# An attention and feed-forward block on eight cores: eight places for the opening's split weights, four raw buffers, late high parts on ScalarE, and new orders of work

## The diff under test

- The split weights of the opening get eight places: four in `tiles`, four in the half of `ht_parts` that the transposed input of the last two groups fills later. GpSimd makes all 16 low parts and five of the high parts; VectorE makes none of either (before: three high and two low parts). GpSimd's first split waits for the core's own normalised rows.
- Three temporaries of the normalisation's Newton steps go to PSUM.
- The value and output weights (the late tiles) get four raw buffers instead of two. The subtraction of the last channel becomes a step of its own (`v`), and 12 of the 16 late high parts move from GpSimd to ScalarE. The loads move in SyncE's order: three more late loads stand before the last unit's totals, and the load of the inverses stands two late loads earlier.
- The last product of the second half of the rows has a bank of its own and no longer waits for the first half's result.
- The transposes of a constant: 31 become 28, then 24, 8, 8 and 40 become 2, 8, 8 and 24.
- All five orders are new.

```diff
-RAWS = 2
+RAWS = 4
 STAGED = 7
-TILE_SLOTS = 4
+TILE_SLOTS = 8
+LATE_SLOTS = 4
 HEAD_SLOTS = 4
 SUM_ROW = DM - 1
-SCRATCH = 8192
-WARM_UP = 31
-WARM_MORE = [24, 8, 8, 40]
+SCRATCH = 2048
+WARM_UP = 28
+WARM_MORE = [2, 8, 8, 24]
 
...
-HI_ON = "AAAAAADAAADAAADA"
-LO_ON = "PPPPPPPPDPPPPDPP"
+LATE_HI_ON = "PPPPAAAAAAAAAAAA"
+LATE_HI_ON_ACT = [(n,) for n in range(len(LATE)) if LATE_HI_ON[n] == "A"]
+HI_ON = "AAAAAAPAAPAAPAAP"
 HI_ON_ACT = [(n,) for n in range(len(TILES)) if HI_ON[n] == "A"]
-HI_ON_DVE = [(n,) for n in range(len(TILES)) if HI_ON[n] == "D"]
-LO_ON_DVE = [(n,) for n in range(len(TILES)) if LO_ON[n] == "D"]
-LO_ON_POOL = [(n,) for n in range(len(TILES)) if LO_ON[n] == "P"]
+LOW_ON = "DDDDDDDD"
+LOW_ON_POOL = [(k,) for k in range(PAIRS) if LOW_ON[k] == "P"]
+LOW_ON_DVE = [(k,) for k in range(PAIRS) if LOW_ON[k] == "D"]
...
+POOL_KINDS = {"W": [(n,) for n in range(len(TILES))], "h": [(g,) for g in range(GROUPS)], "b": [()], "v": ALL_PAIRS, "X": [(n,) for n in range(len(LATE))], "A": LOW_ON_POOL}
+
+PE_ORDER = ("ioiiqquuquuquuquuquuqxxuuquuuuxxSSSSSSSSSStSmxSSxSSxSSxSVStVSmVSSVSSVSVVVtSSSSVSVSmVVSVVSVVSSSVVtSSS"
+            "mVVSVStSVVVSSSSVVSSVVmVVSSVSSSSVVtVmVVSSSVVVVSSSSVVVVVSSSSSSSSSVVtVmVVVVVVSSwVVVVVVVtVVVmVVVVVVVrVba"
+            "rabaaaapppappapppppppppppizfzf")
+ACT_ORDER = ("dGGoGGGqGquuquGuGdquuGqGuuhquuGdqGuxxuquhuuuxxCCCCdCCCjChCCxChCxCECxCHEHCEHExECHCEECHCHEEECHEHCHCHEH"
+             "CcHCEsCEcEECHCEHECCHEHCCHHHEEHCHCECsccEECCEHCCHEEHEHHCCEHHcsCECHcECECHCHEECHEHEECECCHEHHCCEHHHECCHsc"
+             "HEcECCEECHcEsHHECcHHEHCHECECHCCHCCECCEHHEHCEHEEEHCHEHcscEEHEHHCHEEHEHEXEHXXCHECEHHEEHEHEHXHHXkXsccsc"
+             "cbwXbXaaaXXaXaaaXaDDzz")
+DVE_ORDER = ("nloqqunuquuqluuquunquuqluuqYuxxuuuxxMMnMMnMMMMltMMMxMBMBBxMMBxBMLMMLLBBtBMeLBeLMMBMLBLLBBLMBBMxLMBMB"
+             "ececMtMLMLLBBMLLBMBLMLBBLLLMBMMMcctMLBMMLBrBMLLBMBLBLtBMcMLBBcBMMBMLBLLLBMeBrBLMLMMMLeBLMMMLLrtBBLBc"
+             "McBBMLMLBBLcBMLMceLLLrBBMMBLLLLBMBMMLMrMMeMBMMtLLBLBLBeBBBBBBLccLMLBLBrLLLLBBMLBBLLBtLLBLBLLLLcrcccr"
+             "aaAAaaAaAaAAawAaAyZZZZZRZRZZyZZRZZRZRRZZZRZRZRRff")
+POOL_ORDER = ("WWWWWWWWWWWWWWWWvbXhhvhvhvXvXXvvXvXXXXXXXXXXX")
...
         uc_lo = sb("uc_lo", [P, DC, UNITS, COLS], F32R)
         logits = sb("logits", [P, SLOTS, COLS])
         parts = sb("parts", [P, PARTS, 2, COLS], F32R)
-        tiles = sb("tiles", [P, TILE_SLOTS, 2, COLS], F32R)
+        tiles = sb("tiles", [P, LATE_SLOTS, 2, COLS], F32R)
 
...
         def tile_parts(t):
 
             kind, k = t
-            at = TILE_NO[t] % TILE_SLOTS if t in TILE_NO else None
-            if at is not None:
-                return tiles[:, at, :, :]
-            if kind == "v" and k < TILE_SLOTS:
+            if t in TILE_NO:
+                at = TILE_NO[t] % TILE_SLOTS
+                if at < LATE_SLOTS:
+                    return tiles[:, at, :, :]
+                c, half = divmod(at - LATE_SLOTS, 2)
+                return ht_parts[:, :, c, SEQ // 2 + half * COLS:SEQ // 2 + (half + 1) * COLS]
+            if kind == "v" and k < LATE_SLOTS:
                 return tiles[:, k, :, :]
             if kind == "o" and k >= PAIRS // 2:
                 return parts[:, k - PAIRS // 2, :, :]
-            at = k - TILE_SLOTS if kind == "v" else k + PAIRS - TILE_SLOTS
+            at = k - LATE_SLOTS if kind == "v" else k + PAIRS - LATE_SLOTS
             return ht_parts[:, :, :, :].rearrange("p s c n -> p (s c n)")[:, at * 2 * COLS:(at + 1) * 2 * COLS].rearrange("p (s n) -> p s n", s=2)
...
         product = ps("product", [P, DC, COLS])
         max_rows = ps("max_rows", [P, COLS])
         shared = ps("shared", [P, 2, COLS])
+
+        heron_std, heron_first, heron_half = laid(max_rows[:, :], *[(2 * GROUP,)] * 3)
 
         own_loaded = sem("own_loaded")
...
-
         def tile_there(eng, n):
 
             eng.wait_ge(staged_loaded[n % STAGED], 16 * (n // STAGED + 1))
             if n >= TILE_SLOTS:
                 eng.wait_ge(front_filled, tile_used(TILES[n - TILE_SLOTS]))
 
-        def hi_there(eng, n):
-
-            eng.wait_ge(act_hi_done if HI_ON[n] == "A" else dve_hi_done, no_of(n, HI_ON, HI_ON[n]))
+        def raw_there(eng, n):
+
+            kind, k = LATE[n]
+            if kind == "v":
+                eng.wait_ge(base_taken, DC * (k + 1))
+            else:
+                eng.wait_ge(raw_loaded[n % RAWS], 16 * (n // RAWS + 1))
+
+        def late_there(eng, n):
+
+            if n == 0:
+                eng.wait_ge(front_filled, len(FRONT))
+            if n == LATE_SLOTS:
+                eng.wait_ge(scored, len(ALL_FILLS))
+            if LATE[n] == ("o", PAIRS // 2):
+                eng.wait_ge(pv_done, len(ALL_FILLS))
 
         def split(eng, n):
 
-            eng.wait_ge(pool_split if LO_ON[n] == "P" else dve_split, no_of(n, LO_ON, LO_ON[n]))
+            eng.wait_ge(tile_split, n + 1)
+
+        def head_lo(eng, k):
+
...
             n = k % HEAD_BANKS
             return product[:, n, :] if n < DC else score[:, HEAD_BANKS - 1 - n, :]
 
-        def end_bank(b):
-            return product[:, b, 0:DM]
+        def end_bank(r, b):
+            return product[:, b, 0:DM] if r == 0 else score[:, b, 0:DM]
 
         def quant_bank(r):
...
             sp.dma_start(wf_rows[:, :, :], w_ffn).then_inc(ffn_loaded, 16)
-            for n in range(TILE_SLOTS + 1):
+            for n in range(LATE_SLOTS + 1):
                 load_late(n)
-            for v in range(MOVED):
+            for v in range(MOVED - 1):
                 move_totals(v)
-            for n in range(TILE_SLOTS + 1, PAIRS + TILE_SLOTS + RAWS):
+            for n in range(LATE_SLOTS + 1, LATE_SLOTS + RAWS):
+                load_late(n)
+            move_totals(MOVED - 1)
+            for n in range(LATE_SLOTS + RAWS, PAIRS + RAWS):
                 load_late(n)
             sp.wait_ge(inverse_out, 16 * MOVED)
             sp.wait_ge(lo_done, inverse_room)
             sp.dma_start(inv[:, 1:1 + MOVED, :].rearrange("p u n -> p (u n)"),
                          inverse_rows.rearrange("(a u) n -> a (u n)", a=1).broadcast_to([P, MOVED * COLS])).then_inc(inverse_in, 16)
-            for n in range(PAIRS + TILE_SLOTS + RAWS, len(LATE)):
+            for n in range(PAIRS + RAWS, len(LATE)):
                 load_late(n)
             for r in range(HALVES):
                 sp.wait_ge(result_done, r + 1)
...
-                hi_there(pool, n)
-                low(staged[:, n % STAGED, :], tile_parts(TILES[n]), pool_split)
+                src, both = staged[:, n % STAGED, :], tile_parts(TILES[n])
+                if n == 0:
+                    pool.wait_ge(h_done, 1)
+                if HI_ON[n] == "A":
+                    pool.wait_ge(act_hi_done, HI_ON[:n + 1].count("A"))
+                else:
+                    tile_there(pool, n)
+                    pool.tensor_scalar(both[:, 0, :], src, 1.0, 1.0, ALU.mult, ALU.mult).then_inc(pool_hi_done, 1)
+                    pool.wait_ge(pool_hi_done, HI_ON[:n + 1].count("P"))
+                low(src, both, tile_split)
+
+            def last_channel(k):
+
+                n = LATE_NO["v", k]
+                src = raw[:, n % RAWS, :]
+                pool.wait_ge(raw_loaded[n % RAWS], 16 * (n // RAWS + 1))
+                pool.wait_ge(base_loaded, 16 * (k + 1))
+                for c in range(DC):
+                    cols = src[0:P - c, c * 2 * P:(c + 1) * 2 * P]
+                    pool.tensor_tensor(cols, cols, base[0:P - c, :], ALU.subtract).then_inc(base_taken, 1)
 
             def late(n):
 
-                kind, k = LATE[n]
                 src, both = raw[:, n % RAWS, :], tile_parts(LATE[n])
-                pool.wait_ge(raw_loaded[n % RAWS], 16 * (n // RAWS + 1))
-                if kind == "v":
-                    pool.wait_ge(base_loaded, 16 * (k + 1))
-
-                    for c in range(DC):
-                        cols = src[0:P - c, c * 2 * P:(c + 1) * 2 * P]
-                        pool.tensor_tensor(cols, cols, base[0:P - c, :], ALU.subtract).then_inc(base_taken, 1)
-                    pool.wait_ge(base_taken, 2 * k + 2)
-                if n == 0:
-                    pool.wait_ge(front_filled, len(FRONT))
-                if n == TILE_SLOTS:
-                    pool.wait_ge(scored, len(ALL_FILLS))
-                if (kind, k) == ("o", PAIRS // 2):
-                    pool.wait_ge(pv_done, len(ALL_FILLS))
-                pool.tensor_scalar(both[:, 0, :], src, 1.0, 1.0, ALU.mult, ALU.mult).then_inc(late_hi_done, 1)
-                pool.wait_ge(late_hi_done, n + 1)
+                if LATE_HI_ON[n] == "A":
+                    pool.wait_ge(late_act_hi_done, LATE_HI_ON[:n + 1].count("A"))
+                else:
+                    raw_there(pool, n)
+                    late_there(pool, n)
+                    pool.tensor_scalar(both[:, 0, :], src, 1.0, 1.0, ALU.mult, ALU.mult).then_inc(late_hi_done, 1)
+                    pool.wait_ge(late_hi_done, LATE_HI_ON[:n + 1].count("P"))
```

(62 more changed lines are left out.)

13 lines of the change are left out of this document (1 added, 12 removed).

## What the kernel has to compute

```python
# HEADS = 16, head size 128
def attention(x, w_q, b_q, w_k, b_k, w_v, b_v, w_o, b_o):
    q, k, v = ((x @ w + b).reshape(1, 2048, 16, 128) for w, b in ((w_q, b_q), (w_k, b_k), (w_v, b_v)))
    logits = einsum('bthd,bThd->bhtT', q, k) * rsqrt(128)
    logits = logits - 1e10 * (1 - causal_mask)
    attn = einsum('bhtT,bThd->bthd', softmax(logits), v).reshape(1, 2048, 2048)
    return attn @ w_o + b_o

def ffn(x, weight):            # both in blocks of 128, rounded to fp8 e4m3 and back
    return quant_dequant(x) @ quant_dequant(weight).T

x = x + attention(layernorm(x), ...)
x = x + ffn(layernorm(x), ffn_weight)
```

## Baseline

| | us |
|---|---|
| device time, median of 3 runs | 301.4 (300.17 to 301.69) |
| device time of the profiled execution | 300.99 |
| its span on the slowest core | 299.5 |

### One profiled run, no edit

How to read it: one execution, slowest core, us unless ns; L and a number is a source line. 1 busy time by engine, 2 the same in 40 slices (tenths; PEclk the granted TensorE clock), 3 DMA queues, 4 the chain that set the end, 5 groups by cost and what they waited for, 6 DMA issues and landing times.

```text
span 299.5 us, 5382 instructions; the slowest of 8 cores (297.0 to 299.5 us)
## 1 busy us (share of the span) xinstructions
PE 273.1 (91%) x1491; PEld 234.2 (78%) x1491; DVE 225.9 (75%) x435; ACT 173.4 (58%) x335; POOL 81.1 (27%) x81
## 2 busy tenths in 40 slices
PE   7987597999989999999999999999994999899992
PEld 7987595777868888878888888888873887789891
DVE  3189989869987889769857778979178996629584
ACT  3388574697735777457656655967144865616200
POOL 2475273389552000000000000000007458625000
PEclk9999797999999999999999999999997799999998
DMA  6778500220230000000000000000002333470001
GB/s 160 230 176 180 191 0 0 54 56 1 58 75 28 1 2 1 0 4 0 1 3 0 2 0 3 1 1 1 2 9 49 58 81 85 159 215 2 0 2 36
DMA packets 9257, 14.43 MB, mean 48 GB/s; under 512 B 2822, under 2 KB 4230, under 8 KB 9100
## 3 DMA queue, kind: packets, MB, share of 16 engines
q1 hardware_dynamic: 9228, 14.08, 18.6%
HBM read 13.79 MB, written 0.29 MB: 47 GB/s over the span
## 4 chain that ended last, share of the span: by engine, by line
PE 59%; DVE 13%; DMA 10%; issue 8%; POOL 4%; ACT 3%; SPq 1%; DVEq 1%; POOLq 0%; ACTq 0%
PE score L575 28%; PE product L575 22%; DMA raw<-w_v 5%; DMA logits<-inverse_rows 3%; PE shared L575 3%; PE max_rows L791 2%; DMA raw<-w_o 2%; POOL raw L532 2%; PE max_rows L784 1%; POOL ht_parts L515 1%; DVE parts L1073 1%; DVE largest L1053 1%; ACT h_parts L897 1%; DVE parts L1019 1%; DVE uc_lo L945 1%
## 5 line engine op out<-in xcount | busy, mean ns | idle before, releaser
L575 PE MATMUL score<-uc_hi,ht_parts 128*128 128x512 f32 (+1 forms) x304 | 97.3, 383 | 3.3 <-DVE uc_lo L945 1.9
L575 PE MATMUL product<-parts,h_parts 128*128 128x512 f32 (+1 forms) x420 | 99.2, 386 | 0.8 <-DVE parts L1073 0.6
L575 PEld LDWEIGHTS product<-parts,h_parts 128*128 128x128 f32 x420 | 77.0, 191 | 16.6 <-issue 1.8
L575 PEld LDWEIGHTS score<-uc_hi,ht_parts 128*128 128x128 f32 x304 | 56.8, 190 | 15.3 <-issue 5.1
L863 ACT ACTIVATE logits<-score 128x512 f32<-128x512 f32 x72 | 40.8, 572 | 33.1 <-DVE largest L1053 18.0
L575 PE MATMUL score<-uc_lo,ht_parts 128*128 128x512 f32 (+1 forms) x152 | 57.4, 378 | 0.0
L1053 DVE TENSOR_TENSOR largest<-score,largest 128x512 f32<-128x512 f32 (+1 forms) x64 | 41.9, 655 | 20.4 <-PE score L575 16.5
L1073 DVE TENSOR_TENSOR parts<-logits,parts 128x512 fp32r<-128x512 f32 x72 | 52.4, 743 | 4.6 <-ACT parts L875 4.3
L868 ACT ACTIVATE logits<-logits 128x512 f32<-128x512 f32 x72 | 42.1, 602 | 15.6 <-DVE logits L1067 15.4
L1067 DVE TENSOR_TENSOR logits<-logits,max_rows 128x512 f32<-128x512 f32 x72 | 45.2, 649 | 4.7 <-PE max_rows L663 3.8
L875 ACT ACTIVATE parts<-logits 128x512 fp32r<-128x512 f32 x72 | 42.3, 602 | 8.8 <-PE product L575 7.7
(11 more groups left out here) (145 smaller groups left out, 312.7 us busy)
## 6 DMA issues: line engine op xcount, KB each, us to landing
logits<-w_q SPq DMA_DIRECT2D x8, 256.0 KB, 5.0
logits<-w_k SPq DMA_DIRECT2D x8, 256.0 KB, 4.9
logits<-x SPq DMA_DIRECT2D x4, 512.0 KB, 8.4
raw<-w_v SPq DMA_DIRECT2D x8, 256.0 KB, 5.3
raw<-w_o SPq DMA_DIRECT2D x8, 256.0 KB, 3.2
logits<-inverse_rows SPq DMA_DIRECT2D x1, 1536.0 KB, 9.9
base<-w_v_last SPq DMA_DIRECT2D x8, 128.0 KB, 4.6
y<-x_own SPq DMA_DIRECT2D x1, 256.0 KB, 2.6
```

The lines of the kernel that those rows point to most:

```text
L575: mm = pe.matmul(dst, lhs[a], rhs[b], start=start and i == 0, stop=stop and i == 2)
```

## Forecast, written ahead of the run

TensorE was taken as the bound, busy for 273 of 299.5 us. Gains of 2.5 + 3 + 1.5 + 4 + 0.5 = 11.5 us, less 3 us given back, led to 293 us, range 288 to 299.5.

## Timing with the edit

The edit saved 6.7% of the run time.

| | before | after |
|---|---|---|
| median | 301.54 us (300.17 to 320.62, 4 runs) | 280.39 us (279.84 to 283.64, 4 runs) |
| span of the profiled execution, slowest core | 299.5 us | 278.6 us |

The ratio of the means is 0.9334, with a 95% interval of 0.9275 to 0.9393 (the run of 320.62 us was in a slower state of the chip and is left out of it). The forecast was 293 us with 288 as its lower end: the direction was right, but less than half of the gain was forecast.

A forecast was written before the change was run, and what follows sets the result against it.

The forecast's parts named there:

- The first transposes 2.5 us earlier: Opening: 22 warm-up transposes fewer and GpSimd held back until the own rows are done bring the first transposes about 2.5 us earlier.
- 3 us of idle time in the rest of the opening: Opening, 30 to 47 us: TensorE stands still for 5.6 us, of which the relieved splits win back 3 us.
- eight places instead of four let the splits run ahead: Opening: eight places for split weights let the splits run ahead; no size of its own, within the opening's gain.
- 1.5 us for the clock in the opening: 47 to 53 us: granted clock 0.72 of full speed after the thin stretch; 1.5 us of it counted as won.
- 4 us at the end of the scores: 224 to 232 us: TensorE idles 4.4 us for the last two units' maxima; products kept for those waits give back 4 us.
- 0.5 us for the earlier late weights and the end: Last stage: earlier value weights and late high parts on ScalarE take GpSimd and two transfers off its path, 0.5 us.
- 3 us taken off because VectorE is busy behind the opening: Just behind the opening: VectorE, 13.35 of 15 us busy, loses part of the head start; 3 us off the gain.

## Review

### Why the prediction was right in direction and far too small

It said 301.4 - 8.5 = 293 us, at least 288; the kernel takes 280.4 us, ratio 0.9334 to before. **The main cause is that TensorE no longer waits for in-order queues that stand behind the wrong work, and at none of these places does a later stage take the time back.** Three separate reversals in the changed kernel show it. With the old order of the last scores, TensorE needed 9.4 us more from the first score to the value weights (mean over the cores), and the kernel took 291.4 us instead of 280.4, part of it by a clock of 0.81 on six cores. With two raw buffers and all late high parts on GpSimd it took 289.3 us, and with VectorE making four high parts and the temporaries of the normalisation's Newton steps in SBUF 290.9. These are losses against the new orders and not shares of the 21 us; they need not add up. On the slowest core TensorE's idle time fell from 26.4 to 15.7 us, and its clock, which fell to half at three places before the last stage, stays at 1.00 until that stage.

**The first transposes 2.5 us earlier: right in size (2.4 us), half right in its reasons.** They come at 7.90 us instead of 10.30. The prediction named the 24 transposes of a constant ahead of them and the two normalisations of the own rows. Before, the rows were ready at 8.12 us, and only the constant's transposes stood in the way; after, the rows are ready at 7.74 and set the start. The normalisations take 0.41 us each instead of 0.89 with GpSimd held back, and without that the start would wait for them longer.

**3 us of idle time in the rest of the opening: mis-sized (5.4 us), and wrong on one of its reasons.** The step that said "eight places instead of four let the splits run ahead" fails: with four places and all else changed the kernel took 280.6 us and the first score came 0.4 us later (mean over the cores). What counts is that VectorE makes no high parts, and that the Newton steps' temporaries lie in PSUM. With both undone GpSimd waited 15.2 us for high parts of 0.42 us each, because they stood in VectorE's queue behind other steps, and the first score came 10.5 us later. With the temporaries alone undone it came 4.1 us later. (The slowest of the Newton steps' small operations averaged 0.71 us before; the prediction said up to 0.64.) The prediction priced the high parts by their duration (1.10 us) and not by who waits behind them, though the groups of the kernel before show GpSimd waiting 7.6 us for three of them. It also counted five high parts on GpSimd; there are four.

The Trainium skill, "SBUF — State Buffer", section "SBUF: two separate sides", says that VectorE and GpSimd share one pair of ports as an exclusive lock, and that an instruction that needs it blocks until the other's is done. The trace agrees: three operations on four numbers a row took 1.01, 0.80 and 0.50 us with their temporaries in SBUF and 0.16 us each with them in PSUM, and the first time that they ran, each of the three ended within 0.1 us of the end of one of GpSimd's splits.

**1.5 us for the clock in the opening: of the right size.** The clock was 0.72 from 47 to 53 us before, at a TensorE that was busy for 5.98 of the 6 us, so about 1.7 us were lost (an estimate from these rows); now it is 1.00 there. This stretch lies behind the first score. With transposes of a constant in three of TensorE's waits, the kernel before kept the clock at full speed on half of its cores in the opening and on all of them at the last maxima, and gained 2.1 us in all, 1.5 of it ahead of the first score. So the clock alone is a small part, and most idle time is not cured by filling it.

**4 us at the end of the scores: right place, mis-sized.** The stage from the first score to the value weights fell from 213.2 to 204.0 us on the slowest core, of which 1.5 and 4 us were forecast. By the rows, an estimate, about 3.7 of the 9.3 us lie in its first 40 us (1.7 by the clock, and 2.0 of idle time, 2.6 before and 0.6 after, that the prediction had not counted), and about 5.5 at its end. The prediction added up the idle time that TensorE shows there, 4.4 us between 224 and 232 us. It did not look at VectorE: TensorE ran 11 products in a row up to 216 us, which left VectorE nothing to do for 6.7 us, and from 225 to 232 us VectorE had the last maxima and the work on other units to do at once. With the old order of the last scores put back, and everything else changed, the stage took 210.9 us instead of 201.0 on a core at full clock, with the same hole of 6.67 us and the same waits of 3.3 and 1.1 us.

**0.5 us for the earlier late weights and the end: the step that failed in kind.** The last two stages won 2.8 and 1.1 us. The prediction looked at GpSimd and two transfers, and missed that SyncE's queue is in order: the 1.5 MB load of the inverses waits behind loads that wait for raw buffers. It left at 258.5 us before (1.8 us ahead of the first product with the value weights), where VectorE waited 2.3 us for it and TensorE 1.0 us for the heads that it scales, and at 237.2 after (6.0 us ahead), where the trace puts no wait down to it. With two raw buffers and all late high parts on GpSimd it left 3.4 us behind that product, VectorE waited 10.6 us for it, and the stage took 34.4 us instead of 24.2. Buffers and high parts were undone together, so their shares stay open, and the rest of the 2.8 us was not separated. The 1.1 us at the end were not tested by a run. The trace shows 16 transposes of a constant fewer there: the next transposes stand right behind them in both kernels, and come 2.5 us into the stage instead of 4.2.

**3 us taken off because VectorE is busy behind the opening: wrong.** Nothing was given back. With the opening of before in the changed kernel the first score came 12.6 us later, at 51.8 us (5.3 of it a wait where the old order met the new), and the stage up to the value weights took 204.02 us, beside 203.96. With VectorE's high parts and temporaries put back it came 10.5 us later, and that stage took 201.7 us beside 201.9 (means over the cores). A busy share of 13.35 in 15 us said that VectorE had work, not that TensorE was waiting for it further on.

The misses add up: 2.3 us in the opening with its start (7.8 measured, 5.5 forecast), 3.8 from the first score to the value weights (9.3 and 5.5), 3.4 in the last two stages and 3.0 not given back make about 12.5 us, the distance from 293 to 280.4.

### What to carry to other kernels

When several in-order queues feed one bound engine, price a step by what stands behind it in its queue, not by its duration: a 0.42 us operation held another engine for up to 9.3 us here. Look for a starved helper engine well ahead of the bound engine's visible wait (here it ran dry at 211 us, and the long wait came at 227), and for one late transfer behind loads that wait for buffers. Where a baseline ran on several chips, look at its clock on each before a ratio is trusted: here ratios said 8.0 and 1.8 us where the traces showed 10.5 and 5. Take off a give-back only where the rows of the later stage show the bound engine waiting; otherwise a head start goes through to the end.

### What the runs showed of the hardware

- Three of the six operations on four numbers a row took up to 1.01 us on average beside a busy GpSimd (up to 1.24 with four high parts on VectorE as well) and 0.16 us with a PSUM operand in place of an SBUF one. The other three, two reciprocals and a last product, took 0.15 to 0.19 us either way.
- A granted clock of 0.81 held over whole stretches, so that it was no mean of full and half speed: on six of eight cores with the old order of the last scores and on two with the filled waits, from about 230 us to the last stage. TensorE was busy there (windows of core 4, old order of the last scores), whereas the half-speed falls of this case follow idle time (before, TensorE was busy for 1.97 of the 4 us up to 228, and the clock was 0.57 in the 4 us behind):

```profile
252.00:256.00 4.00, 4.00 (x33) 0.81 0.55 205
268.00:272.00 4.00, 4.00 (x33) 0.81 0.00 0
```

The six cores needed 38.1 to 38.5 us from the value weights to the end, the two at full clock 35.7 and 36.0. The changed kernel shows no such stretch in its profiled execution, though its cores are as busy; it ran on another chip. What sets it off stays open.
